# A decoder layer on eight cores: cross-attention placed in one bank and other orders of work on all engines

## The diff under test

The transposes of the cross-attention go to `t_bank[:, 1]`, the bank that held its energies, in place of `s_bank[:, 2]`; they no longer wait for the last maxima. The transposed queries and keys are copied as 32-bit words, two bf16 elements in each. ScalarE copies the second half of the first queries. Both products of `Wo` with the mixing matrix stand behind the last transposed values, and the two products of x with it stand ahead. The orders of all four engines are new; statements not shown were only put into functions.

```diff
-        kT_banks = (s_bank[:, 1], t_bank[:, 3], t_bank[:, 2], t_bank[:, 2])
-        qT_banks = (s_bank[:, 0, 0:OWN * 2], t_bank[:, 2, 0:OWN * 2], t_bank[:, 2])
+        kT_banks = (s_bank[:, 1], s_bank[:, 2], t_bank[:, 2], t_bank[:, 2])
+        qT_banks = (s_bank[:, 0, 0:OWN * 2], t_bank[:, 3, 0:OWN * 2], t_bank[:, 2])
-        aT_bank = s_bank[:, 2]
-        st_banks = tuple(t_bank[:, n] for n in (0, 1, 0, 1) + (2, 0, 1) * 4)
-        st_before = (None, None, 0, 1, None, 2, 3) + tuple(range(4, 13))
+        aT_bank = t_bank[:, 1]
+        st_banks = tuple(t_bank[:, n] for n in (0, 0, 1, 0) + (2, 1, 0) * 4)
+        st_before = (None, 0, None, 1, None) + tuple(range(2, 13))
...
+            stack_queries(1)
+            key_parts(2)
+            stack_queries(2)
+            key_parts(3)
+            gains_scaled()
+            weights_scaled(0)
+            split_maxima(0)
+            later_masks()
+            own_gathered()
+            weights_scaled(1)
+            cross_scaled(0)
+            cross_scaled(1)
             split_maxima(1)
...
-                nc.scalar.activation(k_tr[:, 4 * quad:4 * quad + 4].rearrange("p u b k -> p (u b k)"),
-                                     kT_banks[quad].bitcast(BF16), ACT.Copy).then_inc(kT_out[quad], 1)
+                nc.scalar.activation(k_tr[:, 4 * quad:4 * quad + 4].rearrange("p u b k -> p (u b k)").bitcast(F32),
+                                     kT_banks[quad], ACT.Copy).then_inc(kT_out[quad], 1)
...
+            queries_out(0)
+            keys_out(0)
+            keys_out(1)
+            context_out()
+            keys_out(2)
+            queries_out(1)
+            cross_exp()
+            queries_out(2)
+            values_out()
+            maxima_out(0)
+            prob_exp(0)
+            cross_out()
+            prob_exp(1)
+            maxima_out(1)
+            prob_exp(2)
...
-                elif head == 1:
-                    pe.wait_ge(e_exp, TB)
+                elif head == 2:
+                    pe.wait_ge(aT_out, TB)
...
-                pe.wait_ge(s_max, PAIRS)
...
             maxima_transposed(0)
-            scores_transposed(0)
-            queries_transposed(2)
-            scores_transposed(1)
             scores(4)
             keys_transposed(3)
+            scores_transposed(0)
+            cross_transposed()
+            maxima_transposed(1)
+            scores(5)
+            scores_transposed(1)
             scores_transposed(2)
+            scores(6)
             scores_transposed(3)
...
             scores_transposed(15)
-            weights_mixed(0)
+            residual_mixed(0)
             pv_transposed(2)
             times_v(3)
+            residual_mixed(1)
+            pv_transposed(3)
+            weights_mixed(0)
+            heads_transposed(0)
             weights_mixed(1)
-            pv_transposed(3)
-            heads_transposed(0)
-            residual_mixed()
             heads_mixed(0)
...
+            early_maxima(0)
+            late_maxima(0)
+            key_part2(3)
+            early_maxima(1)
+            queries_out(1, 0)
+            late_maxima(1)
+            cross_maxima()
+            late_maxima(2)
+            early_maxima(2)
+            cross_inverse()
+            queries_out(2, 0)
+            early_maxima(3)
+            late_maxima(3)
+            keys_out(3)
...
+            values_copy(0)
+            combine(0, 0)
+            mix_centred()
+            lambda_dots()
...
+            first_gates_copy()
+            first_variance()
+            half_deviation()
```

More of the change, by code:

```diff
@@ L300, in stack_queries, with later_masks, key_parts @@
                                         by_stack(upper(query_rows(q_r, group)), 2), ALU.subtract).then_inc(q_stacked, 1)
[L302 to L316, removed]
+            def later_masks():
+                pool.wait_ge(loaded["unseen"], 16)
+                pool.wait_ge(later_zeros, 1)
+                nc.gpsimd.tensor_copy(mT[:].rearrange("p q m (a i) -> p (q m) a i", a=3)[:, :, 0::2],
+                                      later.unsqueeze(1).unsqueeze(1).to_broadcast([P, 4, 2, HALF])).then_inc(later_made, 1)
+            def key_parts(quad):
+                pool.wait_ge(k_rest, 2)
+                key_part(quad, 0, k_f)
+                key_part(quad, 1, k_r)
             def split_maxima(quad):
@@ L322, in split_maxima, with cross_scaled, own_gathered, gains_scaled @@
                 maxima_rest(nc.gpsimd, quad, 1).then_inc(m_parts, 1)
[L324 to L335, removed]
+            def cross_scaled(i):
+                pool.wait_ge(e_inverse, 1)
+                pool.wait_ge(e_exp, TB)
+                link(nc.gpsimd.tensor_scalar(e_sb[:, i], e_sb[:, i], erec[:, i:i + 1], -2.0 / T, ALU.mult, ALU.add))
+                nc.gpsimd.tensor_tensor(e_sb[:, i, blk(i)], e_sb[:, i, blk(i)], ident[:], ALU.add).then_inc(a_ready, 1)
+            def own_gathered():
+                pool.wait_ge(loaded["x_tr"], 16)
+                own = x_tr[:].rearrange("p a e t -> p e a t")[:, :, :, 0:HALF]
+                nc.gpsimd.tensor_copy(x_own[:].rearrange("p e (a t) -> p e a t", a=TB), own).then_inc(x_gathered, 1)
+            def gains_scaled():
+                pool.wait_ge(loaded["small"], 16)
+                nc.gpsimd.tensor_scalar(g_scaled[:], g_sb[:], HEAD_SCALE, 0.0, ALU.mult, ALU.add).then_inc(g_ready, 1)
+            def weights_scaled(e):
+                pool.wait_ge(loaded["wo"], 16)
+                pool.wait_ge(loaded["small"], 16)
                 nc.gpsimd.tensor_scalar(wo_sb[:, e], wo_sb[:, e], g_sb[:, e:e + 1], HEAD_SCALE,
@@ L401, in values_out, with first_keys @@
                                      ACT.Copy).then_inc(v_out, 1)
[L403 to L414, removed]
+            def first_keys(quad):
+                act.wait_ge(k_out, 1)
+                key_part(quad, 0, k_f)
+                act.wait_ge(k_rest, 1)
+                key_part(quad, 1, k_r)
             def maxima_out(quad):
@@ L453, in lambda_exp @@
                 nc.scalar.activation(lam_e[:], lam_d[:], ACT.Exp).then_inc(lam_exp, 1)
[L455 to L473, removed]
             def mixed_copy(e):
+                act.wait_ge(g_ready, 1)
                 act.wait_ge(mixed_ready, e + 1)
@@ L478, in mixed_copy, with heads_out, mixed_out_to_sbuf, tokens_out @@
                                      scale=g_scaled[:, e:e + 1]).then_inc(mixed_out, 1)
[L480 to L496, removed]
+            def heads_out(e):
+                act.wait_ge(oT_ready, e + 1)
+                nc.scalar.activation(o_tr[:, e], oT_bank[:, blk(e)], ACT.Copy).then_inc(oT_out, 1)
+            def mixed_out_to_sbuf():
+                act.wait_ge(u_ready, 1)
+                nc.scalar.activation(u_sb[:], u_bank[:, 0:E], ACT.Copy).then_inc(u_out, 1)
+            def tokens_out():
+                act.wait_ge(uT_ready, 1)
+                nc.scalar.activation(u_tr[:].rearrange("p e t -> p (e t)"), uT_bank[:, 0:E], ACT.Copy).then_inc(uT_out, 1)
+            def gate_tanh(half):
+                if half == 0:
+                    act.wait_ge(half_rstd_ready, 1)
+                    act.wait_ge(gate_out, 1)
+                else:
+                    act.wait_ge(gate_ready, 2)
+                nc.scalar.activation(th[:, F // 2 * half:F // 2 * half + F // 2], (gate_sb, gate_banks[1])[half], ACT.Tanh,
+                                     scale=half_rstd[:]).then_inc(tanh_done, 1)
+            def hidden_out(j):
                 act.wait_ge(hT_ready, j + 1)
@@ L499, in _ @@
                                      ACT.Copy).then_inc(hT_out, 1)
+            first_keys(0)
+            first_keys(1)
+            queries_out(0)
[13 more added lines that the diff above has]
+            prob_exp(2)
+            prob_exp(3)
+            prob_exp(4)
+            prob_exp(5)
+            maxima_out(2)
+            prob_exp(6)
+            prob_exp(7)
+            prob_exp(8)
+            prob_exp(9)
+            pv_copy(1)
+            maxima_out(3)
+            prob_exp(10)
+            prob_exp(11)
+            prob_exp(12)
+            lambda_exp()
+            prob_exp(13)
+            pv_copy(2)
+            prob_exp(14)
+            prob_exp(15)
+            pv_copy(3)
+            heads_out(0)
+            mixed_copy(0)
+            mixed_copy(1)
+            mixed_out_to_sbuf()
+            heads_out(1)
+            tokens_out()
+            gate_tanh(0)
+            gate_tanh(1)
+            hidden_out(0)
+            hidden_out(1)
+            hidden_out(2)
+            hidden_out(3)
         @block.tensor
@@ L579, in scores @@
                 pe.wait_ge(qT_out[min(pair // 2, 2)], 2)
+                if pair == 1:
+                    pe.wait_ge(kT_out[1], 1)
                 if pair >= 2:
@@ L663, in add, with residual_mixed @@
                 return nc.tensor.matmul(out_ap, lhsT, rhs, start=start, stop=stop, skip_group_check=True)
-            def residual_mixed():
-                pe.wait_ge(x_gathered, 1)
```

(216 more changed lines are left out.)

193 lines of the change are left out of this document (72 added, 121 removed).

## What the kernel has to compute

```python
# x (4, 256, 256); ctx_1024 (4, 256, 128); all float32
def _diff_attn(query, Wq, Wk, Wv, Wo, lq1, lk1, lq2, lk2, g):   # 16 heads, 2 maps each, D = 8
    q = (query @ Wq.T).reshape(B, T, 2 * H, D).transpose(0, 2, 1, 3)
    k = (query @ Wk.T).reshape(B, S, 2 * H, D).transpose(0, 2, 1, 3)
    v = (query @ Wv.T).reshape(B, S, H, 2 * D).transpose(0, 2, 1, 3)
    q = q * scaling
    attn = jnp.einsum('bhtd,bhsd->bhts', q, k)
    attn = jnp.nan_to_num(attn)
    causal = jnp.triu(jnp.full((T, S), -jnp.inf, attn.dtype), k=1)
    attn = jax.nn.softmax(attn + causal, axis=-1)
    ...
    attn = attn.reshape(B, H, 2, T, S)
    attn = attn[:, :, 0] - lam * attn[:, :, 1]
    out = jnp.einsum('bhts,bhsd->bhtd', attn, v)
    rms = jax.lax.rsqrt(jnp.mean(out * out, axis=-1, keepdims=True) + 1e-05)
    out = out * rms * g
    out = out * (1.0 - LAMBDA_INIT)
    out = out.transpose(0, 2, 1, 3).reshape(B, T, H * 2 * D)
    return out @ Wo.T
def _L0_xattn_ref(teacher_logits, teacher_features, Wq, bq, Wk, bk):
    query = jnp.einsum('bnc,dc->bnd', teacher_features, Wq) + bq
    key = jnp.einsum('bnc,dc->bnd', teacher_features, Wk) + bk
    energy = jnp.einsum('bnd,bmd->bnm', query, key)
    attention = jax.nn.softmax(energy, axis=-1)
    x_m = jnp.einsum('bln,bmn->blm', teacher_logits, attention)
    return x_m
x = _layernorm(x + _L0_attn_ref(x, ...), axis=-1)
x = _layernorm(x + _L0_xattn_ref(x, ctx_1024, ...), axis=-1)
x = _layernorm(x + _L0_ffn_ref(x, ...), axis=-1)   # down(silu(x gate) * (x up)), 1024 hidden
return x
```

## Where the time went without the edit

| what | value |
|---|---|
| median of 3 runs | 59.68 us (59.43 to 63.09) |
| profiled execution: time, span | 59.65 us, 57.8 us |
| PE (TensorE matmul) busy | 48.3 us, 84% |
| DVE (VectorE) busy | 32.2 us, 56% |
| ACT (ScalarE) busy | 25.9 us, 45% |
| POOL (GpSimd) busy | 18.3 us, 32% |
| chain that ended last | PE 63%, DVE 10%, DMA 8%, issue 6%, ACT 5%, POOL 2% |
| `masked` maxima, DVE L895 | 32 times 350 ns |
| `prob`, ACT L428 | 16 times 485 ns |
| `rms`, POOL L341 | 4 times 1027 ns |

### Its profile

One profiled execution on the slowest core, in us unless ns is written; L12 is line 12 of the kernel. 1 busy time (PEld: TensorE's weight loads), 2 busy tenths in 40 slices (PEclk: granted clock), 3 DMA queues, 4 the chain that ended last, 5 costly groups with the idle time before them and its releaser, 6 DMA issues.

```text
span 57.8 us, 1050 instructions; the slowest of 8 cores (55.0 to 57.8 us)
## 1 busy us (share of the span) xinstructions
PE 48.3 (84%) x339; PEld 32.8 (57%) x339; DVE 32.2 (56%) x141; ACT 25.9 (45%) x58; POOL 18.3 (32%) x46
## 2 busy tenths in 40 slices
PE   4995999999998539797799999996899999999000
PEld 1322969869884418365577676864845444886000
DVE  3830079388947993999619837371096374600430
ACT  0810057548649794782699961532300415250000
POOL 4930001906299902086200661094005000000310
PEclk9999999999999999999999999999999999999999
DMA  0399799999999920000000000000000000000002
GB/s 0 89 234 286 195 252 311 272 332 340 318 260 336 386 85 0 0 0 0 0 0 11 0 0 0 6 0 0 0 0 0 0 0 0 11 0 0 0 0 91
DMA packets 2597, 5.51 MB, mean 95 GB/s; under 512 B 544, under 2 KB 1696, under 8 KB 2208
## 3 DMA queue, kind: packets, MB, share of 16 engines
q1 hardware_dynamic: 2304, 5.18, 28.9%
q10 hardware_dynamic: 288, 0.26, 1.9%
HBM read 5.31 MB, written 0.13 MB: 94 GB/s over the span
## 4 chain that ended last, share of the span: by engine, by line
PE 63%; DVE 10%; DMA 8%; issue 6%; ACT 5%; POOL 2%; POOLq 1%; DVEq 0%
PE t_bank L505 10%; DMA wk_sb<-wkT 8%; PE s_bank L663 7%; PE t_bank L712 6%; PE s_bank L712 6%; PE s_bank L635 6%; PE t_bank L622 3%; PE t_bank L530 3%; PE t_bank L513 3%; PE t_bank L560 2%; DVE masked L895 2%; PE t_bank L616 2%; PE t_bank L663 2%; PE s_bank L586 2%; POOL rms L341 2%
## 5 line engine op out<-in xcount | busy, mean ns | idle before, releaser
L895 DVE CUSTOM_DVE_ANT_0 masked<-s_bank,seen_late 128x128 bf16<-128x128 f32 (+1 forms) x32 | 9.3, 350 | 1.3 <-PE s_bank L586 1.3
L428 ACT ACTIVATE prob<-t_bank 128x384 f32<-128x384 f32 x16 | 7.4, 485 | 1.5 <-PE t_bank L622 1.2
L341 POOL TENSOR_TENSOR rms<-ss,half_power 128x4 f32<-128x4 f32 x4 | 4.1, 1027 | 7.0 <-DVE ss L955 7.0
L622 PE MATMUL t_bank<-mT,pick_sb 128*128 128x384 bf16 x16 | 5.2, 328 | 0.9 <-ACT mT L423 0.9
L616 PE MATMUL t_bank<-q_tr,k_tr 128*128 128x256 bf16 x16 | 4.4, 276 | 1.0 <-ACT e_sb L448 1.0
L736 PE MATMUL s_bank<-const-bfloat16-1.0 128*128 128x512 bf16 x9 | 4.0, 626 | 0.8 <-PEq L1110 0.8
L505 PEld LDWEIGHTS t_bank<-wk_sb,x_tr 128*128 128x128 f32 x16 | 3.5, 323 | 1.8 <-DMA x_tr<-xT 1.5
L505 PE MATMUL t_bank<-wk_sb,x_tr 128*128 128x128 f32 x16 | 3.9, 426 | 0.6 <-DMA wk_sb<-wkT 0.6
L663 PE MATMUL s_bank<-wd_sb,hT 128*128 128x256 f32 x16 | 4.0, 380 | 0.0
L635 PE MATMUL s_bank<-prob,v_sb 128*32 128x256 f32 (+1 forms) x64 | 3.5, 331 | 0.3 <-DVE maxima L895 0.3
L584 PE MATMUL s_bank<-k_tr,q_tr 128*128 128x128 bf16 x16 | 3.0, 218 | 0.7 <-issue 0.6
(11 more groups left out here) (148 smaller groups left out, 114.1 us busy)
## 6 DMA issues: line engine op xcount, KB each, us to landing
wg_sb<-wgT SPq DMA_DIRECT2D x1, 1024.0 KB, 9.9
wu_sb<-wuT SPq DMA_DIRECT2D x1, 1024.0 KB, 12.2
wd_sb<-wdT SPq DMA_DIRECT2D x1, 1024.0 KB, 15.0
x_tr<-xT SPq DMA_DIRECT2D x1, 256.0 KB, 4.3
wv_sb<-wvT SPq DMA_DIRECT2D x1, 256.0 KB, 5.8
wo_sb<-woT SPq DMA_DIRECT2D x1, 256.0 KB, 6.9
wo_by_out<-woN SPq DMA_DIRECT2D x1, 256.0 KB, 7.5
wk_sb<-wkT ACTq DMA_DIRECT2D x1, 128.0 KB, 4.5
```

Of the source, the lines that this page charges most:

```text
L341: nc.gpsimd.tensor_tensor(rms[:, quad], ss[:, quad], half_power[:], ALU.pow).then_inc(rms_ready, 1)
L428: nc.scalar.activation(prob[:, unit].rearrange("p m c -> p (m c)"), st_banks[unit][:, 0:2 * MAP], ACT.Exp, scale=SCALING).then_inc(exp_don ...
L622: nc.tensor.matmul(bank, pick_sb[:, head % 4], mT[:, head // 4 % 2].rearrange("p m c -> p (m c)"), start=False, stop=True, skip_group_chec ...
L895: ins = nc.vector.tensor_tensor_reduce(masked[:, j, cols], s_bank[:, j, cols], mask, 1.0, LOWEST, ALU.add, ALU.max, maxima[:, pair // 2, l ...
```

## A guess before measuring

TensorE was taken to fill up from the first scores to the last transposed values; 0.44 + 1.0 + 1.06, or 2.5 us, less some 0.3 us gave 2.2 us faster: 57.5 us, range 56.3 to 59.1 us.

## On the chip

The edit saved 7.6% of the run time.

The changed kernel takes 54.99 us (median of four, 54.88 to 56.36) against 59.55 us: the ratio is 0.924, 95% interval 0.916 to 0.933. That is 4.56 us less, where 2.2 us were forecast.

The account below looks back on a forecast made before the run.

Parts of the forecast that it names:

- What bounds the kernel: First scores to last transposed values: TensorE is the engine that fills up, with 2.5 us idle in two stretches.
- The pauses: TensorE's 2.5 us idle between first scores and last transposed values: earlier maxima fill some of it, counted as 1.0 us.
- queries that leave on two engines: Ahead of the first scores: queries leave on two engines instead of twice on VectorE, 0.44 us off the chain.
- The weight products behind the last values: Two weight products (0.86, 1.06 us) leave the stretch ahead of the last values, products of x replace them: 1.06 us less.
- the tighter order behind the values: Behind the values: a deduction of some 0.3 us from the 2.5 us sum.
- The 2.8 us in which TensorE was said to wait behind the values: TensorE's wait for the combination and the 1.03 us power, 2.8 us, where the two weight products were to go.
- The 32-bit copies: ScalarE's three copies of keys: each loses about 0.4 us, from 1.02 to 0.60 us; VectorE's copies gain nothing.
- The way to the other side: Cross-attention's transposes block TensorE ahead of the sixth pair's scores until GpSimd has scaled both blocks: 60.2 us; slower 0.06.
- The later variance: Variance behind the copy of the gates: first tanh starts about 1 us later, within the slack of the products beside it.

## Afterwards

### Why the prediction was right in its direction and wrong in its size

The forecast was 57.5 us, 56.3 to 59.1 us, 2.2 us faster; the kernel took 54.99 us, 4.56 us faster. The main cause of the measured outcome: most of TensorE's pauses between the first scores and the last values are gone, 1.93 us of 2.85 us of idle time on an undisturbed core, and with them a fall of its clock to 1.2 GHz that those pauses brought on, which took 1.3 to 1.5 us on every traced core that fell. Moving the two weight products gave 0.8 us.

- **What bounds the kernel: TensorE, with idle time to be filled. Right.** It still bounds it: on an undisturbed core it is busy for 20.79 of 21.71 us there, and for all 5.16 us behind the last values.
- **The pauses: mis-sized.** 1.0 us of filled pauses was counted, and 0.44 us for queries that leave on two engines. The idle time between the first scores and the last values fell from 2.85 to 0.92 us, and the stretch from the first projections to the first scores from 5.34 to 5.04 us: 2.2 us in place of 1.44 us. The step that failed was discounting it for ScalarE's new copies ahead of the second exponential: TensorE's own list, with more scores and products between the waits, covered them, and the one new wait is 0.7 us. No run separates which of the new orders removed which pause.
- **The clock: missing, the largest error.** The page of the kernel before showed a granted clock of full speed in all 40 slices, and the forecast took idle time at its own length. But the page is of one core; three others of the same execution had mean clocks of 0.968, 0.947 and 0.939, the first with this fall, the others with a lower clock late in the kernel. In each of 35 further executions of that kernel at least one core had a mean granted clock of 0.971 or less, and the traced cores near 0.97 had fallen to 0.50 for about 3 us behind pauses of 1.05 and 0.59 us; one of them lost 1.43 us against its neighbour there. The slowest core sets the time, and in 25 of 34 executions it had such a mean clock. In the other 9 it had 0.996 or more, and the one of these that was traced had a late front (57.7 us, with a fallen core at 57.2 us). With the pauses filled by six matmuls that compute nothing (and two more at the start), and every wait kept, the kernel took 58.40 us in place of 59.42 us and no core fell; that is less than the cost of a fall because the slowest core of the traced execution was then one that reached its first scores late, at 11.04 us; with the two at the start alone it took 59.67 us. In one execution with those two, no core happened to fall, and it took 57.83 us.
- **The weight products behind the last values: the direction right, the size too large.** 1.06 us was counted, less 0.3 us for the tighter order behind the values; put into the kernel before alone, the new tail gave 0.82 us, 0.68 us of it between the first scores and the first gate product. The products of x that took their place needed 0.43 and 0.63 us in the changed kernel, not 0.86 us together. The 2.8 us in which TensorE was said to wait behind the values were mostly filled with other products: it was idle for 0.68 of 5.12 us there. The added work took up just that, and the stretch grew to 5.16 us, so the 0.3 us was too much.
- **The 32-bit copies: the durations right, their part in the gain none.** Each copy of keys on ScalarE fell from 1.02 to 0.60 us, and VectorE's stayed at 0.69 us, as forecast. With the 16-bit copies put back the changed kernel took 54.99 us, the same: the first scores came 0.47 us later, and the stretch behind them was 0.54 us shorter. ScalarE waits for the cross-attention's maxima there, 1.50 us with short copies and 0.80 us with long ones, and the longer copies vanish in that wait.
- **The way to the other side: real and harmless.** TensorE does wait for GpSimd at the cross-attention's transposes, 0.7 us. With those transposes late again the kernel took 55.59 us, 0.6 us more, 0.33 us of it between the first scores and the first gate product, where TensorE now waited 1.2 us for GpSimd's split of the maxima.
- **The later variance: right.** The first tanh starts 3.63 us behind the start of the first gate product where it was 2.55 us, 1.1 us later, and from that product to the end of the last instruction on VectorE an undisturbed core took 13.4 us in both kernels.

The sum as measured, for a core that fell in the kernel before: 2.9 us from the first projection to the first gate product, of which 0.7 us is the tail and 2.2 us the pauses and the front, and 1.3 to 1.5 us of the fall, 4.2 to 4.4 us in all. The 0.2 to 0.4 us that are left of 4.56 us were not split; the fronts also differ from core to core and from run to run.

### What to carry to other kernels

A pause of TensorE can cost more than its length: look at the granted clock of every core in the windows behind it, not only at the page of one, since the slowest core sets the time. Before reordering, the cheapest test is to fill the pause with matmuls that nothing uses; what that gains is the least that the clock costs, since another core may then be the slowest (here 1.0 us was gained, where a fall cost 1.3 to 1.5 us). A shorter instruction gains nothing on an engine that waits for another right behind it, so ask for the next wait before pricing it.

### What was not expected of the hardware

- Identical pauses led to a fall on some cores and not on others of the same execution: cores 1 and 3 of one execution both paused for 1.05 and 0.59 us, and only core 1's clock fell, for eight transposes in 1.06 us in place of 0.61 us. The Trainium skill, "TensorE: Matmul & The Clock Gate", Part 1, calls the point at which the clock rises at a kernel's start variable from run to run. The first eight projections fit that, with 1.05 to 2.05 us from core to core of these runs; the fall in the middle of the kernel is another such thing, and it too varies from core to core of one execution.
- A core can run its projections at about half the pace of others while the clock column shows 1.00. Core 7 before, which waited 0.62 us for its first weights:

```profile
5.38 2.05 PE L505 MATMUL t_bank<-wk_sb,x_tr 128*128 128x128 f32 x8 [0.62 <-DMA wk_sb<-wkT]
```

and core 4, which waited 0.54 us:

```profile
5.30 1.13 PE L505 MATMUL t_bank<-wk_sb,x_tr 128*128 128x128 f32 x8 [0.54 <-DMA wk_sb<-wkT]
```

  The same kind of front stood on core 1 of the changed kernel with the late cross-attention (2.05 us, span 54.7 us against 52.8 to 53.5 us), so the change does not remove it. The two waits differ by 0.08 us, and what decides between the two paces is not shown.
- ScalarE's copy out of PSUM went by elements, not bytes: 1024 of 16 bits took 1.02 us, the same bytes as 512 of 32 bits 0.60 us. VectorE took 0.69 us for either.
